# Edge sums of a graph layer: softmax weights and every second scan input held in PSUM, rows grouped by head

## What was changed

The exponentials go to a PSUM tile psW instead of columns of wrow, with one buffer for all steps. A row is now stored by head: 64 features, a column that holds 1, and the source score, 264 values in all. Weighing multiplies the features and the column of ones by the weights in one instruction for the first tile and one for the other three (before: four instructions), and so also makes the denominators' column. The ones come from a third matmul per tile in the projection. Where the scan's channel half is 1, d_bx is written in place over its PSUM input, and the scan reads it there; the other half keeps an SBUF buffer. To make room in PSUM, turned selection matrices and target scores share one tile, so turning waits until the scores were added. TensorE sums two tiles of the chunk before it turns a selection and two after; ScalarE makes the weights of the step's own chunk, no longer of the next. Each exponential waits for the weighing before it.

```diff
@@ -34,6 +34,8 @@
 EP = NC * CH
 ET = EP // P
 ROW = D + H
+WID = F + 1
+ROWG = H * (F + 2)
 STEPS = NC + NT
 QUADS = STEPS // 4
 TBL = 512
...
@@ -190,11 +192,12 @@
             gatT = sb("gatT", [P, 2, D], F32, c)
             gat = sb("gat", [P, 2, D], F32, c)
             ablk = sb("ablk", [P, 2, 2 * H], F32, c)
-            w0 = sb("w0", [P, 2, D + 2 * H], F32, c)
+            w0 = sb("w0", [P, 2, ROWG + H], F32, c)
+            unit = sb("unit", [1, ROWG + H], F32, c)
             xg = sb("xg", [P, 2, G, D], F32, c)
             hg = sb("hg", [P, 2, G, D], F32, c)
             hT = sb("hT", [P, G, 2, P], F32, c)
-            rg = sb("rg", [P, 2, G, ROW], F32, c)
+            rg = sb("rg", [P, 2, G, ROWG], F32, c)
             st = sb("st", [P, G, 6], F32, c)
             mv = sb("mv", [P, G, 2], F32, c)
             sd = sb("sd", [P, G], F32, c)
...
@@ -252,10 +255,17 @@
                 def _(dve):
                     link = Chain(dve, dl)
                     dve.memset(ablk[:, :, :], 0.0).then_inc(ablk_zero, 1)
+                    link(dve.memset(w0[:, :, :], 0.0))
+                    link(dve.memset(unit[:, :], 0.0))
+                    dve.memset(unit[:, 0:ROWG].rearrange("o (h f) -> o h f", h=H)[:, :, F:F + 1], 1.0).then_inc(w0_ready, 1)
+                    by_head = lambda c: w0[:, c, 0:ROWG].rearrange("p (h f) -> p h f", h=H)
                     dve.wait_ge(w_loaded, ONE + 160)
-                    dve.tensor_copy(w0[:, :, 0:D], gatT[:, :, :]).then_inc(w0_ready, 1)
+                    for f in range(2):
+                        dve.tensor_copy(by_head(f)[:, :, 0:F], gatT[:, f, :].rearrange("p (h f) -> p h f", h=H)).then_inc(w0_ready, 1)
                     dve.wait_ge(v_ready, ONE + 1)
-                    dve.tensor_copy(w0[:, :, D:D + 2 * H], psV[:, 0:4 * H].rearrange("p (c k) -> p c k", c=2)).then_inc(w0_ready, 1)
+                    for f in range(2):
+                        dve.tensor_copy(by_head(f)[:, :, F + 1], psV[:, f * 2 * H:f * 2 * H + H]).then_inc(w0_ready, 1)
+                    dve.tensor_copy(w0[:, :, ROWG:ROWG + H], psV[:, 0:4 * H].rearrange("p (c k) -> p c k", c=2)[:, :, H:2 * H]).then_inc(w0_ready, 1)
 
                     def norm(g, p, pair):
                         dve.wait_ge(x_loaded[p], ONE + pair * 16 + 16)
...
@@ -348,9 +358,10 @@
                                     pe.wait_ge(rows_copied, ONE + g * G + u - 1)
                                 else:
                                     pe.wait_ge(rows_copied, ONE + g * G)
+                                pe.matmul(psR[:, (p + u) % 2, 0:ROWG + H], ones[0:1, :], unit[:, :], start=True, stop=False)
                                 for f in range(2):
-                                    ins = pe.matmul(psR[:, (p + u) % 2, 0:D + 2 * H], hT[:, u, f, :], w0[:, f, :],
-                                                    start=(f == 0), stop=(f == 1))
+                                    ins = pe.matmul(psR[:, (p + u) % 2, 0:ROWG + H], hT[:, u, f, :], w0[:, f, :],
+                                                    start=False, stop=(f == 1))
                                 ins.then_inc(proj_done, 1)
 
                     with pe.Fori(0, NG // 2) as pair:
...
@@ -1001,11 +1012,15 @@
                                  "scored squares_begun squared ring_seen pen_added tgt_added maxed w_ready prod_ready main_done evac_done").split()}
         gathered = [sem(f"gathered{u}", start=0) for u in range(4)]
 
+        heads = lambda rows: rows.rearrange("p t (h f) -> p t h f", h=H)
+
         class Gat:
 
 
-            def __init__(self, psAcc, psSelT, psSt):
-                self.psAcc, self.psSelT, self.psSt = psAcc, psSelT, psSt
+            def __init__(self, psAcc, psS, psW):
+                self.psAcc, self.psW = psAcc, psW
+
+                self.psSelT, self.psSt = psS[:, 0:KT * P], psS[:, KT * P:KT * P + 2 * KT * H].bitcast(F32)
 
             @staticmethod
             def at_least(eng, name, count):
...
@@ -1041,6 +1056,8 @@
             def turn(self, pe, j, u):
                 pe.wait_ge(e["selb_ready"], ONE + j + 1)
                 self.at_least(pe, "selT_ready", j)
+
+                self.at_least(pe, "tgt_added", j)
                 for t in range(KT):
                     ins = pe.transpose(self.psSelT[:, t * P:(t + 1) * P], selb[:, u, t, :], ident_b[:, :])
                 ins.then_inc(e["selT_turned"], 1)
...
@@ -1065,7 +1082,6 @@
             def target_scores(self, pe, j, p):
                 tile = pe.value_load(tile_row[0:1, dyn(j, 1)], min_val=0, max_val=NT)
                 pe.wait_ge(e["selT_ready"], ONE + j + 1)
-                self.at_least(pe, "scored", j)
                 for t in range(KT):
                     for q in range(3):
                         ins = pe.matmul(self.psSt[:, t * H:(t + 1) * H], selT[:, p, t, :],
...
@@ -1106,29 +1122,32 @@
                 self.scores_max(dve, j, p)
 
 
-            def weights(self, act, j, p, u):
+            def weights(self, act, j, p):
                 act.wait_ge(e["scored"], ONE + j + 1)
-                self.at_least(act, "main_done", j - 3)
-                act.activation(wrow[:, u, :, D:ROW], score[:, p, :, :], ACT.Exp, bias=negc[:, 0:1]).then_inc(e["w_ready"], 1)
-
-
-            def weigh(self, dve, j, u, tiles=range(KT)):
+                self.at_least(act, "prod_ready", j)
+                act.activation(self.psW[:, 0:KT * H].rearrange("p (t h) -> p t h", t=KT), score[:, p, :, :], ACT.Exp, bias=negc[:, 0:1]
+                               ).then_inc(e["w_ready"], 1)
+
+
+            def weigh(self, dve, j, u, a=0, b=KT):
                 dve.wait_ge(e["w_ready"], ONE + j + 1)
-                for t in tiles:
-                    ins = dve.tensor_tensor(wrow[:, u, t, 0:D].rearrange("p (h f) -> p h f", h=H),
-                                            ring[:, u, t, 0:D].rearrange("p (h f) -> p h f", h=H),
-                                            wrow[:, u, t, D:ROW].unsqueeze(2).to_broadcast([P, H, F]), ALU.mult)
-                if KT - 1 in tiles:
+                self.at_least(dve, "main_done", j - 3)
+                ins = dve.tensor_tensor(heads(wrow[:, u, a:b, :]), heads(ring[:, u, a:b, :])[:, :, :, 0:WID],
+                                        self.psW[:, a * H:b * H].rearrange("p (t h) -> p t h", h=H).unsqueeze(3)
+                                        .to_broadcast([P, b - a, H, WID]), ALU.mult)
+                if b == KT:
                     ins.then_inc(e["prod_ready"], 1)
 
 
-            def sum_edges(self, pe, j, u):
-                pe.wait_ge(e["prod_ready"], ONE + j + 1)
-                pe.wait_ge(e["sel32_ready"], ONE + j + 1)
-                self.at_least(pe, "evac_done", j - 1)
-                for t in range(KT):
+            def sum_edges(self, pe, j, u, a=0, b=KT):
+                if a == 0:
+                    pe.wait_ge(e["prod_ready"], ONE + j + 1)
+                    pe.wait_ge(e["sel32_ready"], ONE + j + 1)
+                    self.at_least(pe, "evac_done", j - 1)
+                for t in range(a, b):
                     ins = pe.matmul(self.psAcc[:, u % 2, 0:ROW], sel32[:, u % 2, t, :], wrow[:, u, t, :], start=(t == 0), stop=(t == KT - 1))
-                ins.then_inc(e["main_done"], 1)
+                if b == KT:
+                    ins.then_inc(e["main_done"], 1)
 
 
             def tile_of(self, eng, j):
...
@@ -1145,16 +1164,16 @@
             scope[0] = c
             ld = {n: sb("ld_" + n, [P, 2, 2, T], F32, c) for n in ("dt", "dtx", "xc", "sz")}
             d_a = sb("d_a", [P, 2, T], F32, c)
-            d_bx = sb("d_bx", [P, 2, T], F32, c)
+            d_bx = sb("d_bx", [P, T], F32, c)
             hseq = sb("hseq", [P, 2, T], F32, c)
             hc = sb("hc", [P, 2, T], F32, c)
             yg = sb("yg", [P, 2, T], F32, c)
             psAcc = ps("psAcc", [P, 2, 512], F32, c)
-            psSelT = ps("psSelT", [P, 2 * KT * P], BF16, c)
-            psSt = ps("psSt", [P, 512], F32, c)
+            psS = ps("psS", [P, 1024], BF16, c)
+            psW = ps("psW", [P, 512], F32, c)
             psBC = ps("psBC", [P, 2, 512], F32, c)
             psY = ps("psY", [P, 2, 512], F32, c)
-            gat = Gat(psAcc, psSelT, psSt)
+            gat = Gat(psAcc, psS, psW)
             m = {n: sem(n) for n in ("bc_ready bx_ready da_free da_ready scanned unit_done hc_free y_read y_stored y_primed "
                                      "picked max_cleared").split()}
             ld_loaded = [sem(f"ld_loaded{u}") for u in range(2)]
...
@@ -1209,31 +1228,34 @@
                     for u in range(3):
                         gat.select(act, u, u)
                     gat.copy_turned(act, 0, 0)
-                    gat.weights(act, 0, 0, 0)
+                    gat.weights(act, 0, 0)
                     gat.copy_turned(act, 1, 1)
                     gat.stage_idx(act, 4, 0)
 
-                    def step(q, u):
-                        j = q * 4 + u
+                    def prepare(j, u):
```

(56 more changed lines are left out.)

## The computation

```python
proj = (x @ gat_w.T).reshape(n, NH, FOUT)
s_src = jnp.sum(proj * gat_a_src, -1)
s_tgt = jnp.sum(proj * gat_a_tgt, -1)
e = jax.nn.leaky_relu(s_src[src] + s_tgt[tgt], 0.2)
exp_e = jnp.exp(e - jnp.max(e))
denom = jax.ops.segment_sum(exp_e, tgt, num_segments=n)
attn = exp_e / (denom[tgt] + 1e-16)
agg = jax.ops.segment_sum(proj[src] * attn[:, :, None], tgt, num_segments=n)
...
def step(h, t):
    dA_t, dBx_t, C_t = t
    h = dA_t * h + dBx_t
    return (h, h @ C_t)
_, y = lax.scan(step, jnp.zeros((xc.shape[1], D_STATE), xs.dtype), (dA, dBx, Cm))
```

## The kernel as it stood

| what | value |
|---|---|
| time, median of 3 runs | 6822.15 us (6816.91 to 6822.17) |
| span of the profiled execution | 6814.5 us |
| busy over the span: PE, DVE, ACT, POOL | 4613.3, 3928.5, 2679.7, 4004.2 us |
| gathers of the first layer | 1812, from 1033.0 to 3815.2 us |
| one such gather, min / median / max | 942 / 949 / 1803 ns |
| busy within 1300 to 3700 us (390 steps): PE, DVE, ACT, POOL | 1816.1, 1682.8, 1491.8, 1924.9 us |
| TensorE clock granted within 1300 to 3700 us | 0.84 of full speed |
| projection matmuls (line 352) | 196 of 386 ns (median), from 38.4 to 134.9 us |

### Its profile

The page is one execution under the profiler, slowest core; times in us unless marked ns, Lnnn a source line. Parts: engine busy times, 40 slices in busy tenths (PEclk is TensorE's granted clock), DMA queues, the critical chain, the costliest instruction groups (busy, mean ns, idle before and its releaser), DMA issues. The chain is left out here.

```text
span 6814.5 us, 103054 instructions
## 1 busy us (share of the span) xinstructions
PE 4613.3 (68%) x20575; PEld 3002.6 (44%) x20576; DVE 3928.5 (58%) x10229; ACT 2679.7 (39%) x6606; POOL 4004.2 (59%) x3652
## 2 busy tenths in 40 slices
PE   4730566777777777777777646646777777777774
PEld 3620224555555455455545545543444444444442
DVE  4887575777666677676677557754333333333334
ACT  2048356666666666666666345540000000000000
POOL 0001007878788888888888411107777777777774
PEclk8555777888888888888888878876666666666665
DMA  4011333333333333333333421113433433433334
GB/s 124 11 56 41 102 103 111 100 101 99 100 86 99 100 100 100 100 99 89 97 100 90 127 62 44 43 59 104 107 106 106 107 107 106 106 106 107 106 107 140
DMA packets 299567, 640.28 MB, mean 94 GB/s; under 512 B 69222, under 2 KB 180083, under 8 KB 299379
## 3 DMA queue, kind: packets, MB, share of 16 engines
q0 software_dynamic: 175168, 486.13, 26.5%
q1 hardware_dynamic: 124339, 153.51, 6.9%
HBM read 562.08 MB, written 77.30 MB: 94 GB/s over the span
## 5 line engine op out<-in xcount | busy, mean ns | idle before, releaser
L1023 POOL DMA_INDIRECT ring<-row_d,idx_stage x1812 | 2231.2, 1231 | 886.6 <-issue 547.6
L1990 POOL DMA_INDIRECT ring<-row_d,idx_stage x1712 | 1619.9, 946 | 682.3 <-issue 513.1
L2039 PE MATMUL psAcc<-ring,sel 128*128 128x260 f32 x3424 | 1572.0, 608 | 601.5 <-issue 278.6
L2039 PEld LDWEIGHTS psAcc<-ring,sel 128*128 128x128 f32 x3424 | 904.7, 291 | 1268.4 <-issue 725.3
L2025 DVE TENSOR_TENSOR acc<-acc,psAcc 128x260 f32 x856 | 363.8, 425 | 1378.1 <-PE psAcc L2039 1377.0
L1130 PE MATMUL psAcc<-wrow,sel 128*128 128x260 f32 x3616 | 1144.9, 471 | 0.4 <-DVE wrow L1118 0.3
L1996 ACT COPY idx_stage<-src_tbl 128x2 uint32 (+1 forms) x856 | 163.9, 192 | 1988.0 <-PE psAcc L2039 1962.5
L1130 PEld LDWEIGHTS psAcc<-wrow,sel 128*128 128x128 f32 x3616 | 821.6, 239 | 148.1 <-DVE wrow L1118 1.6
L1330 PE MATMUL psY<-hc,ident 128*128 128x448 f32 x896 | 558.9, 711 | 306.5 <-DVE hc L1278 300.7
L1118 DVE TENSOR_TENSOR wrow<-ring,wrow 128x256 f32<-128x256 f32 x1808 | 677.2, 415 | 0.0
L1052 ACT COPY selT<-psSelT 128x512 bf16<-128x512 bf16 x454 | 266.0, 586 | 932.4 <-PE psSelT L1045 920.2
(11 more groups left out here) (328 smaller groups left out, 5712.8 us busy)
## 6 DMA issues: line engine op xcount, KB each, us to landing
ring<-row_d,idx_stage POOLq DMA_INDIRECT x3524, 2.8
xg<-in_x SPq DMA_DIRECT2D x14, 896.0 KB, 5.6
row_d<-rg SPq DMA_DIRECT2D x7, 910.0 KB, 5.2
row_d<-acc SPq DMA_DIRECT2D x7, 910.0 KB, 6.8
h_d<-hg SPq DMA_DIRECT2D x7, 896.0 KB, 9.2
keys<-key_d SPq DMA_DIRECT2D x1, 6272.0 KB, 18.4
xs<-hs_d SPq DMA_DIRECT2D x14, 448.0 KB, 5.2
sz_d<-sz SPq DMA_DIRECT2D x14, 448.0 KB, 5.6
```

What stands on the lines that cost most here:

```text
L1023: pool.indirect_dma_start(ring[:, u, t, :], None, row0_d, bass.IndirectOffsetOnAxis(idx_stage[:, u, t:t + 1], 0)).then_inc(gathered[u], 16)
L1990: pool.indirect_dma_start(ring1[:, u, t, :], None, row1_d, bass.IndirectOffsetOnAxis(idx1[:, u, t:t + 1], 0)).then_inc(gathered1[u], 16)
L2039: ins = pe.matmul(psAcc[:, p, 0:ROW], sel1[:, p, t, :], ring1[:, u, t, :], start=(t == 0), stop=(t == KT1 - 1))
```

## Measured

New time over old: 0.9466, so faster.

The kernel takes 6455.0 us (median of 4 runs, 6448.6 to 6460.9) against 6822.16 us before (4 runs): ratio 0.9466, 95% interval 0.9454 to 0.9478.

The account below looks back on a forecast made before the run. The prediction took GpSimd's gathers to set the loop's pace. From 6822.16 us before, 403 us less in the loop and 30 us more in the projection gave about 6,450 us, with 6,360 to 6,600 us in 8 of 10 cases.

Parts of the forecast that it names:

- What bounds the loop: First layer's edge-sum loop: GpSimd's gathers and the issue between them fill the whole window, 6.15 us a step of four gathers.
- What slows the gathers: In the loop, VectorE instructions with SBUF operands alone hold GpSimd up; undisturbed, four gathers take 5.0 us.
- The loop's gain: First layer's loop, 448 steps: a step falls by 0.90 us to 5.25 us, 403 us less.
- that 0.25 us: In each loop step, the remaining scans and small score operations were estimated to add 0.25 us to 5.0 us.
- The projection's cost: Projection: 196 matmul instructions become 294, 98 x 0.386 us = 38 us more TensorE work, counted as 30 us.
- The total: Whole kernel: predicted 6,450 us, faster with chance 0.92.
- The rival of a new chain: Loop: single weight buffer and turn's wait chain ScalarE, VectorE, TensorE; step 6.25 us, kernel 6,897 us; chance of slower 0.06.

## Afterwards

### Why the prediction was right, and where two of its sizes were off

**What bounds the loop: right.** The prediction took GpSimd's gathers as the pace of the loop, since their busy time and issue gaps filled the whole stretch. They fill it after the change too, at 974 ns a gather instead of 1236, and a step fell from 6.15 to 5.13 us.

**What slows the gathers: right, and the main cause of the result.** VectorE instructions whose tensor inputs all lie in SBUF hold up a gather that begins under them. Before, 421 gathers begun under the weighing took 1.682 us in the mean; after, with the weights in PSUM, 432 took 0.947 us. With the weights and every scan input moved back to SBUF and all else of the change kept, the gathers took 1.225 us and the kernel 6902.7 us, more than the 6815.7 us of the kernel before beside it. Its loop was 19 us shorter than before the change, where the kernel after has 465 us: nearly the whole gain hangs on the operands' place, and all the rest of the change (fewer weighing instructions, the new orders, the shared buffers) comes to 19 us without it. VectorE itself hardly gained by the place: the large weighing takes 0.955 us (median) with the weights in PSUM and 0.960 us with them in SBUF. What the place alone would bring with the old weighing and the old orders was not run.

**The loop's gain: too small.** The prediction left 0.25 us a step to the scans and score operations that stay in SBUF and came to 403 us. The loop became 465 us shorter. The term that failed is that 0.25 us: with 974 ns against an undisturbed 949 ns the rest costs 4 x 0.025 = 0.10 us a step. Before, gathers under scans lost 139 us in 390 steps, 0.36 us a step, so half the scans would have left 0.18 us. Half as many gathers did fall under an SBUF scan as before (184 in 415 steps, against 340 in 390), but they began later in it and lost 0.24 us each and no longer 0.41. The rest of the 0.25 us was put to small score operations, and the gathers that began under these lost 0.01 us in the mean. A hold-up at a scan still shifts the next gather into the large weighing, as it did before (all 358 gathers held by scans before, all 198 after), but there it is no longer held a second time.

**The projection's cost: far too small.** The prediction priced the added matmuls at the 386 ns of the old ones and counted 30 us. The loop began 109 us later. The step that failed is taking the duration as given: the added matmuls contract over one row, and with them in between, the old matmuls took 654 ns too, the duration of TensorE's 1.2 GHz level (a run of the same projection code shows a granted clock of 0.52 of full speed from 140 to 240 us, with the same durations). With the same matmul made 128 rows deep they took 389 ns, the loop began 24 us later than before the change, and the kernel took 6373.8 us, 81 us less. The estimate of 30 us would have been good for a deep matmul.

**The total: close because the two errors nearly cancel.** 62 us too little gain in the loop and 79 us too little loss ahead of it leave the forecast of 6450 us 5 us from the measured 6455.0 us. By these two terms it should be 17 us off; the other 12 us are the difference between the profiled executions, from which the terms are read (355 us apart), and the medians (367 us apart). The hit is weaker evidence than it looks: that the two errors cancel is luck.

**The rival of a new chain: not seen as a limit.** The prediction's way to a slower kernel was that the single weight buffer and the turn's wait tie ScalarE, VectorE and TensorE together at 6.25 us a step. The wait exists, 223 us of VectorE's idle time in 2000 us ends with the exponentials, but GpSimd's idle time a gather is what it was (0.307 us, 0.305 before) and the step is 5.13 us.

### What to carry to other kernels

Where GpSimd issues indirect gathers back to back, look at its spread of durations, not the mean: here a minimum of 0.94 us with many at 1.76 us meant that something held it, and sorting the gathers by the VectorE instruction running beneath them named it. Moving one input of that instruction to PSUM can free it, and hold-ups in a row can line up, so their gains need not add. Price an added matmul only after asking whether the stage's matmuls keep their clock with it: padding a one-row matmul with zero rows was worth 81 us here.

### What the runs showed of the hardware that was not expected

- With one-row matmuls between full ones, TensorE stayed at 1.2 GHz through a stage of 200 us, though from 140 to 240 us it was busy 89 of 100 us; with the same matmuls made 128 rows deep (the added rows zero) it did not: 654 against 389 ns.
- A gather held by an SBUF scan ended 0.75 to 0.77 us after that scan's end, whatever its own start (358 before, 198 after): it stands still until the VectorE instruction is through.
- The clock column can read 1.00 through a stage whose matmul durations are those of the lower level; another run of the same code read 0.52 there.
- Hold-ups of GpSimd interact. Weights in PSUM alone took 415 us off the variant with everything in SBUF, the scan's operand alone 281 us, both 448 us.
